# A fused decoder kernel: context attention's scores made in the quantised stage, its softmax in the recurrence's tail

## The chip, the cores and the metric

One NeuronCore of one Trainium2 chip. The metric is device time in microseconds (us), the median of three runs of the whole kernel, which is one launch.

## The reference

A decoder of two layers on x (4 batches, 256 tokens, 256 features), fp32. Each step adds to x what it computes from layernorm(x): softmax attention with 16 heads; a SmoothQuant int8 gated product with operands of each batch; a gated product with 2:4 sparsified activations; a Mamba-like selective scan (states 16, channels 512); the context attention; a mixture of 32 experts. The change touches the context attention. In short, for each batch:

```python
query = ctx_1024 @ Wq.T + bq            # (256, 128), from an input, not from x
key   = ctx_1024 @ Wk.T + bk
energy = query @ key.T                  # (256, 256)
attention = softmax(energy, axis=-1)
x = x + layernorm(x) @ attention.T
```

The scores depend on inputs alone. Only the last line needs x as the selective scan leaves it.

## The kernel before

Every engine has its own program, written out by hand in program order, and waits on semaphores. A stage is one or two blocks; at the end of a block all engines wait for each other. The stages in order: attention, quantised, sparse, scan_inputs and scan (the recurrence), context_attention, experts. x stays in SBUF throughout (nm.X), its norm in nm.XN, the transposed norm in nm.xnT.

**quantised.** Four batches are four lanes, each with two PSUM banks, K[l][0] and K[l][1]. Loops run over the lanes step by step: TensorE's transposes and products (lines 910 to 954), ScalarE's scalings, roundings and silus (964 to 1008), VectorE's maxima, clips and dequantisations (1015 to 1082). K[l][1] holds the gate and up product (930) until VectorE has read it (1044, 1046; semaphore ud_r), and is used again only for the last product (954). After the silus (986) ScalarE waits for the second smoothing scales (990), and TensorE for the operands scaled by them (938). Here nm.xnT is read last at 964, early in the stage.

**sparse.** TensorE takes the normed x straight from PSUM; nm.xnT is written near the end (nm.second). SP has no work in the block.

**scan.** 64 units k (4 batches, 4 channel groups, 4 quarters of the states); four units are a slot. For a unit ScalarE makes decays, TensorE inputs, VectorE scans (1871), GpSimd the product with C (1839), TensorE the sums over the states (1933); per slot ScalarE copies half of the sums (1811, `parts`), TensorE adds them (1941) and VectorE gates (1855, `gated`). After batch 3 come its output product (1948), its two additions (1861) and the norm's statistics (160). SP loads the diagonal matrices of B and the rows of C, the last of them as

```python
for m in range(3, 2 * B):
    b, half = (m - 3) // 2, (m - 3) % 2
    if half and b + 2 < B:
        eng.wait_ge(u_r, (b + 1) * KE * NQ)
        keep.load_m(eng, b + 2)
    eng.wait_ge(p_r, (b * KE + KE - 1) * NQ + 2 * half + 2)
    keep.load_c(eng, m)
```

**context_attention.** TensorE: projections (2014), scores (2020), transposes of the normed x (255), transposes of the probabilities (2028), the attention product (2037). ScalarE: biased copies of the projections (2046, Identity), exponentials with their sums (2051), then copies of the transposed norm (263) and of the transposed probabilities (2056). VectorE: aggregates of the norm (169), maxima (2063), the normed x (175), reciprocals of the sums (2069), probabilities (2072), then additions to x and the next norm. GpSimd: the norm's rstd (191, 193).

## Time and profile before

| what | us |
|---|---|
| median of 3 runs (lowest, highest) | 840.87 (840.38, 841.74) |
| the profiled execution, its own time | 839.56 |
| its span in the trace | 837.8 |
| TensorE busy | 730.3 (87%) |
| VectorE busy | 533.3 (64%) |
| ScalarE busy | 418.2 (50%) |
| GpSimd busy | 339.1 (40%) |
| mean granted clock of TensorE, share of full | 0.937 |

Busy time is summed over the span; matmuls are pipelined, so their durations overlap and start-to-start distances say more. PEld is the weight load of TensorE, DVE is VectorE, ACT ScalarE, POOL GpSimd, SP the engine that issues the DMAs. A q behind an engine's name means its sequencer. Times of the trace count from the span's start; the recurrence ends and the context stage begins near 553, the experts begin near 579.

### The profile page before, as it was taken

Reading aid. Unit: us, or ns where it says so; the run is one execution under the profiler, and the core shown is the slowest. Engines: PE = TensorE matmul, PEld = TensorE weight load, DVE = VectorE, ACT = ScalarE, POOL = GpSimd, SP = SyncE. Lnnn points to the kernel's source line nnn. Section 1 sums busy time; section 2 is a strip of 40 time slices with the busy share of each in tenths; the row PEclk is TensorE's granted clock in tenths of the full one; section 3 lists DMA queues with packets and bytes.
Section 4 is the critical chain, followed back from the end, with each engine's and each line's share of the span. In section 5 each row is a group of like instructions: output and inputs, shape, how many; then the busy total and the mean of one; then the engine's idle time right before and its main releaser. Section 6 shows DMA issues by size and latency. Waiting matters only on the chain. (4 is left out here: it accounts for less than half of the span.)

```text
span 837.8 us, 14687 instructions
## 1 busy us (share of the span) xinstructions
PE 730.3 (87%) x5232; PEld 584.6 (70%) x5232; DVE 533.3 (64%) x1061; ACT 418.2 (50%) x865; POOL 339.1 (40%) x238
## 2 busy tenths in 40 slices
PE   5889998554999679729999999987899999999997
PEld 4667776353888655226777777756788888888886
DVE  5755554756677687549999999856534444444443
ACT  3534454674354155668777777443433333333331
POOL 2610030311044412109998989821133333333432
PEclk9989999676899879958999999999799999999999
DMA  9940000000000000566261701001133434334311
GB/s 330 346 167 2 1 2 2 0 2 0 1 1 1 1 1 1 107 114 141 43 160 35 169 23 31 1 1 58 57 102 108 111 103 116 108 111 110 109 44 51
DMA packets 32132, 60.09 MB, mean 72 GB/s; under 512 B 11147, under 2 KB 20619, under 8 KB 30924
## 3 DMA queue, kind: packets, MB, share of 16 engines
q1 hardware_dynamic: 32076, 59.35, 25.5%
q8 instruction: 34, 0.56, 0.3%
q14 instruction: 22, 0.18, 0.1%
HBM read 57.96 MB, written 9.78 MB: 81 GB/s over the span
## 5 line engine op out<-in xcount | busy, mean ns | idle before, releaser
L1871 DVE TENSOR_TENSOR_SCAN m_h<-m_decay,m_u 128x256 f32<-128x256 f32 x256 | 152.3, 665 | 13.3 <-ACT m_decay L1803 8.0
L1803 ACT ACTIVATE m_decay<-m_deltaT,m_A 128x256 f32<-128x256 f32 x256 | 109.1, 497 | 39.4 <-DVE m_h L1871 39.3
L2193 POOL TENSOR_TENSOR e_act<-e_gated,e_share_rows 128x512 f32<-128x512 f32 x48 | 78.8, 1643 | 121.8 <-DVE e_gated L2362 121.8
L1839 POOL TENSOR_TENSOR m_h<-m_h,m_C 128x1024 f32<-128x1024 f32 x48 | 113.4, 2384 | 34.2 <-DVE m_h L1871 34.2
L2362 DVE TENSOR_TENSOR e_gated<-e_silu,e_up 128x512 f32<-128x512 f32 x56 | 38.5, 688 | 108.4 <-ACT e_silu L2327 81.4
L1908 PE MATMUL m_u<-m_b_diag,m_dxT 128*128 128x256 f32 x512 | 82.2, 306 | 5.9 <-PEq L1264 4.0
L2327 ACT ACTIVATE e_silu<-e_gate 128x512 f32<-128x512 f32 x56 | 33.6, 600 | 101.8 <-PE e_gate L280 101.8
L1908 PEld LDWEIGHTS m_u<-m_b_diag,m_dxT 128*128 128x128 f32 x512 | 69.4, 198 | 18.4 <-issue 13.5
L1933 PE MATMUL m_y<-m_h,identity 64*64 64x256 f32 x512 | 69.6, 392 | 0.3 <-ACT m_y_crossed_sb L1811 0.2
L1933 PE MATMUL m_y_crossed<-m_h,identity 64*64 64x256 f32 x512 | 69.6, 392 | 0.0
L280 PE MATMUL e_out<-e_weights_high,e_act_high 128*128 128x256 f32 x224 | 63.5, 283 | 0.8 <-DVE e_act_low L2398 0.8
L280 PE MATMUL e_out<-e_weights_high,e_act_low 128*128 128x256 f32 x224 | 63.5, 283 | 0.0
L280 PE MATMUL e_out<-e_weights_low,e_act_high 128*128 128x256 f32 x224 | 63.5, 283 | 0.0
L670 DVE TENSOR_REDUCE a_neg_max<-a_scores 128x2 f32<-128x512 f32 x64 | 41.2, 686 | 25.5 <-PE a_scores L497 25.5
L2284 ACT ACTIVATE e_weights_high<-e_weights 128x768 fp32r<-128x768 f32 x28 | 23.7, 846 | 56.9 <-PE e_out L280 43.2
L280 PE MATMUL e_gate<-e_x_high,e_weights_high 128*128 128x512 f32 x112 | 45.1, 403 | 2.9 <-DVE e_weights_low L2354 2.9
L2354 DVE TENSOR_TENSOR e_weights_low<-e_weights,e_weights_high 128x768 fp32r<-128x768 f32 x28 | 27.2, 972 | 31.2 <-ACT e_weights_high L2284 31.2
L1122 POOL TENSOR_TENSOR s_kept_low<-s_kept,s_kept_high 128x512 fp32r<-128x512 f32 x16 | 25.2, 1606 | 50.4 <-ACT s_kept_high L1177 50.4
L1933 PEld LDWEIGHTS m_y<-m_h,identity 64*64 64x64 f32 x512 | 30.7, 133 | 21.2 <-issue 4.3
L280 PEld LDWEIGHTS e_out<-e_weights_high,e_act_high 128*128 128x128 f32 x224 | 43.0, 192 | 3.4 <-DVE e_act_low L2398 1.3
L280 PE MATMUL e_gate<-e_x_low,e_weights_high 128*128 128x512 f32 x112 | 44.7, 399 | 0.0
L280 PE MATMUL e_up<-e_x_high,e_weights_high 128*128 128x512 f32 x112 | 44.5, 398 | 0.0
(371 smaller groups left out, 1908.0 us busy)
## 6 DMA issues: line engine op xcount, KB each, us to landing
e_weights<-in_experts SPq DMA_DIRECT2D x28, 384.0 KB, 4.2
diag_scratch<-in_zeros SPq DMA_DIRECT2D x8, 1025.0 KB, 24.2
m_b_diag<-diag_scratch SPq DMA_DIRECT2D x32, 256.0 KB, 10.4
m_C<-c_scratch SPq DMA_DIRECT2D x6, 1024.0 KB, 9.6
e_share_rows<-share_scratch SPq DMA_DIRECT2D x16, 384.0 KB, 3.8
e_share_rows<-share_scratch SPq DMA_DIRECT2D x16, 256.0 KB, 3.9
m_wide<-c_scratch SPq DMA_DIRECT2D x2, 1024.0 KB, 11.9
e_share_rows<-share_scratch SPq DMA_DIRECT2D x16, 128.0 KB, 3.3
```

What stands on the lines that cost most here:

```text
L280: mm = eng.matmul(out, a, b, start=(start and s == 0), stop=(stop and s == len(parts) - 1), skip_group_check=True)
L670: op = eng.tensor_reduce(nmax[:, step % 2, :, 32 * (2 * pair + a)], SC[:, a * 512:(a + 1) * 512].rearrange("p (h t) -> p h t", h=TT), AX.X ...
L1122: eng.tensor_tensor(HL[:, q % 2, j, :], HS[:, j, :], HH[:, q % 2, j, :].bitcast(F32), ALU.subtract).then_inc(hl_r, 1)
L1803: a = eng.activation(dec[:, k % ND, n, :], keep.delta[:, e, b * S:(b + 1) * S], ACT.Exp, scale=keep.A[:, s:s + 1])
L1839: eng.tensor_tensor(hb[:, k % NB, :, :], hb[:, k % NB, :, :], keep.C[m % 3][:, q % 2, :, :], ALU.mult).then_inc(p_r, 1)
L1871: h = eng.tensor_tensor_scan(hb[:, k % NB, n, :], dec[:, k % ND, n, :], inputs[:, n, :], 0.0, ALU.mult, ALU.add)
L1908: mm = eng.matmul(U[k % 2][:, t * TB * NN:(t + 1) * TB * NN], ST[:, e, t, a, :], M[:, b % 2, q, t, :], start=(a == 0), stop=(a == 1))
L1933: mm = eng.matmul(bank[out, 0:S], nm.ident[rows, rows], hb[rows, k % NB, n, :], start=(q == 0 and n == 1), stop=(q == NQ - 1 and n == NN - ...
L2193: eng.tensor_tensor(AC[:, h, :], GU[:, h, :], rows, ALU.mult).then_inc(ac_r.sem, 1)
L2327: eng.activation(SG[:, u % 2, :], GP[u % 2][:, :], ACT.Silu).then_inc(si.sem, 1)
L2354: eng.tensor_tensor(WL[:, r % RING, :], W[:, r % RING, :], WH[:, r % RING, :].bitcast(F32), ALU.subtract)\
L2362: eng.tensor_tensor(GU[:, u % 2, :], SG[:, u % 2, :], UP[u % 2][:, :], ALU.mult).then_inc(gu_r.sem, 1)
```

## The change

- In quantised, after the gate and up products, TensorE makes the context attention's projections and scores in K[l][1]. ScalarE copies the projections with their biases into a part of Q1; VectorE copies the scores to nm.xnT, the first after the second scales, the others between the clips. The last product waits for that copy.
- In sparse, SP stores these scores (1 MB) to DRAM at the block's start; nm.second waits for it.
- In scan, SP loads them back into keep.S, the x2 columns of batches 0 and 1, once the sums of slot 7 are made. In the tail VectorE makes the maxima, and the statistics and aggregates of batches 0 to 2; GpSimd makes their rstd; ScalarE makes the exponentials (into the gate columns of batches 0 and 1) and, after VectorE's reciprocals, scales them. VectorE's probabilities of line 2072 become these ScalarE instructions.
- context_attention keeps the transposes of the probabilities, now first on TensorE and ScalarE, then the norm's transposes, batch 3's aggregate and rstd, and the product.
- The context stage runs inside the buffers of the recurrence, which stay allocated. Three small tiles (maxima, sums, reciprocals) are added to them.

The diff, cut to its core:

```diff
@@ quantised @@
+        qk, qkT = w["x_qk"][0], Q1[:, :, 2:4, :]
+        kept = nm.xnT[:, :, :].rearrange("p k (b f) -> p (k b) f", b=2)
+        qk_ps, qk_sb, energy_ps, kept_r = (nm.sems.new(f"c_{n}") for n in ("qk_ps", "qk_sb", "energy_ps", "energy_sb"))
...
+            eng.wait_ge(w["ctxT"][1], 16)
+            eng.wait_ge(w["x_qk"][1], 16)
+            for l in lanes:
+                ud_r.of(eng, l, 0)
+                for n in range(2):
+                    mm = eng.matmul(K[l][1][:, n * S:(n + 1) * S], qk[:, n * P:(n + 1) * P], ctxT[:, l, :], start=True, stop=True)
+                mm.then_inc(qk_ps, 1)
+            for l in lanes:
+                eng.wait_ge(qk_sb, 2 * l + 2)
+                for h in range(TT):
+                    mm = eng.matmul(K[l][1][:, h * S:(h + 1) * S], qkT[:, l, 0, h * P:(h + 1) * P], qkT[:, l, 1, :],
+                                    start=True, stop=True)
+                mm.then_inc(energy_ps, 1)
...
-                ud_r.of(eng, l, 0)
+                eng.wait_ge(kept_r, l + 1)
...
+                eng.wait_ge(qk_ps, l + 1)
+                for n in range(2):
+                    eng.activation(qkT[:, l, n, :], K[l][1][:, n * S:(n + 1) * S], ACT.Identity,
+                                   bias=qk[:, 2 * P + n:2 * P + n + 1]).then_inc(qk_sb, 1)
...
+            def keep_scores(l):
+
+                eng.wait_ge(energy_ps, l + 1)
+                eng.tensor_scalar(kept[:, l, :], K[l][1][:, :], 1.0, None, ALU.mult).then_inc(kept_r, 1)
+
+            keep_scores(0)
...
+                if l:
+                    keep_scores(l)
...
@@ sparse @@
+        @block.sync
+        def _(eng):
+            eng.dma_start(scores.dram, nm.xnT[:, :, :].rearrange("p k (b f) -> p (k b) f", b=2)).then_inc(scores.out, 16)
...
+            eng.wait_ge(scores.out, 16)
...
@@ Keep @@
+        self.nmax, self.sums, self.rs = (sb(f"c_{n}", [P, B, TT]) for n in ("neg_max", "sums", "rsums"))
+        self.S = self.x2[:, :, 0:TT * S]
+        self.E = self.gate[:, :, 0:TT * S]
...
@@ scan @@
+                if m == 6:
+                    eng.wait_ge(y_r, 2 * KE * NQ)
+                    eng.wait_ge(scores.out, 16)
+                    eng.dma_start(keep.S, scores.dram).then_inc(scores.back, 16)
...
+            def exps(b):
+
+                eng.wait_ge(mx, b + 1)
+                for h in range(TT):
+                    eng.activation(keep.E[:, b, h * S:(h + 1) * S], keep.S[:, b, h * S:(h + 1) * S], ACT.Exp,
+                                   bias=keep.nmax[:, b, h:h + 1], accum_out=keep.sums[:, b, h:h + 1]).then_inc(ex, 1)
+
             parts(SLOTS - 2)
+            exps(0)
+            exps(1)
             parts(SLOTS - 1)
+            exps(2)
+            exps(3)
+            for b in range(B):
+                eng.wait_ge(rs_r, b + 1)
+                for h in range(TT):
+                    eng.activation(keep.S[:, b, h * S:(h + 1) * S], keep.E[:, b, h * S:(h + 1) * S], ACT.Copy,
+                                   scale=keep.rs[:, b, h:h + 1])
...
+            for b in range(B - 1):
+                nm.rstd_of(eng, 4, b)
...
-            gated(SLOTS - 2)
-            gated(SLOTS - 1)
-            for b in range(B - 1):
+            def maximum(b):
+                eng.tensor_reduce(keep.nmax[:, b, :], keep.S[:, b, :].rearrange("p (h t) -> p h t", h=TT), AX.X, ALU.max,
+                                  negate=True).then_inc(mx, 1)
+
+            def normed(b):
                 eng.wait_ge(x_r, TT * (b + 1))
                 nm.statistics(eng, 4, b)
+                nm.aggregate(eng, 4, b)
+
+            eng.wait_ge(scores.back, 16)
+            maximum(0)
+            maximum(1)
+            gated(SLOTS - 2)
+            maximum(2)
+            maximum(3)
+            normed(0)
+            gated(SLOTS - 1)
+            normed(1)
+            normed(2)
+            for b in range(B):
+                eng.wait_ge(ex, TT * (b + 1))
+                eng.reciprocal(keep.rs[:, b, :], keep.sums[:, b, :]).then_inc(rs_r, 1)
...
@@ context_attention @@
-            nm.gpsimd(eng, 4)
+            nm.rstd_of(eng, 4, B - 1)
...
-            eng.wait_ge(w["ctxT"][1], 16)
-            eng.wait_ge(w["x_qk"][1], 16)
             for b in range(B):
-                for n in range(2):
-                    mm = eng.matmul(BANK[b][:, n * S:(n + 1) * S], qk[:, n * P:(n + 1) * P], w["ctxT"][0][:, b, :],
-                                    start=True, stop=True)
-                mm.then_inc(q_ps, 1)
-            for b in range(B):
-                eng.wait_ge(qk_sb, 2 * b + 2)
-                for h in range(TT):
-                    mm = eng.matmul(BANK[b][:, h * S:(h + 1) * S], qkT[:, b, 0, h * P:(h + 1) * P], qkT[:, b, 1, :],
-                                    start=True, stop=True)
-                mm.then_inc(e_ps, 1)
-            nm.tensor(eng, 4, LN)
-            for b in range(B):
-                eng.wait_ge(an_r, TT * (b + 1))
                 for h in range(TT):
                     for k in range(KD):
                         mm = eng.transpose(BANK[b][:, k * S + h * P:k * S + (h + 1) * P], AN[:, b, h, k * P:(k + 1) * P],
                                            nm.ident[:, :])
                 mm.then_inc(t_ps, 1)
+            nm.tensor(eng, 4, LN)
             eng.wait_ge(nm.xnT_ready, 5 * B)
             for b in range(B):
                 eng.wait_ge(at_sb, b + 1)
...
         @block.scalar
         def _(eng):
             for b in range(B):
-                eng.wait_ge(q_ps, b + 1)
-                for n in range(2):
-                    eng.activation(qkT[:, b, n, :], BANK[b][:, n * S:(n + 1) * S], ACT.Identity,
-                                   bias=qk[:, 2 * P + n:2 * P + n + 1]).then_inc(qk_sb, 1)
-            for b in range(B):
-                eng.wait_ge(mx, b + 1)
-                for h in range(TT):
-                    eng.activation(E[:, b, h, :], BANK[b][:, h * S:(h + 1) * S], ACT.Exp, bias=nmax[:, b, h:h + 1],
-                                   accum_out=sums[:, b, h:h + 1]).then_inc(ex, 1)
-            nm.scalar(eng, 4, LN)
-            for b in range(B):
                 eng.wait_ge(t_ps, b + 1)
                 eng.activation(AT[:, b, :, :], BANK[b][:, :].rearrange("p (k t) -> p k t", k=KD), ACT.Copy).then_inc(at_sb, 1)
+            nm.scalar(eng, 4, LN)
 
         @block.vector
         def _(eng):
-            def maxima():
-                for b in range(B):
-                    eng.wait_ge(e_ps, b + 1)
-                    eng.tensor_reduce(nmax[:, b, :], BANK[b][:, :].rearrange("p (h t) -> p h t", h=TT), AX.X, ALU.max,
-                                      negate=True).then_inc(mx, 1)
-
-            nm.vector(eng, 4, beside=maxima)
+            nm.aggregate(eng, 4, B - 1)
             for b in range(B):
-                eng.wait_ge(ex, TT * (b + 1))
-                eng.reciprocal(rs[:, b, :], sums[:, b, :]).then_inc(rs_r, 1)
-                eng.wait_ge(rs_r, b + 1)
-                for h in range(TT):
-                    eng.tensor_scalar(AN[:, b, h, :], E[:, b, h, :], rs[:, b, h:h + 1], None, ALU.mult).then_inc(an_r, 1)
```

## Rows read from the trace of the kernel before

**Rows 1.** Chain of waits from 520 us on, its first DMA: start us, us, what
```profile
578.69 3.15 DMA e_weights<-in_experts
```

**Rows 2.** Timeline, end of the recurrence: start us, us, engine, line, what xcount [idle before <-releaser]
```profile
538.77 4.72 DVE L1871 TENSOR_TENSOR_SCAN m_h<-m_decay,m_u 128x256 f32<-128x256 f32 x8
...
545.00 0.42 DVE L1855 TENSOR_TENSOR xnT<-m_y,m_gateT 128x256 f32<-128x256 f32 x1 [1.51 <-PE m_y L1941]
...
547.13 0.38 ACT L1811 ACTIVATE m_y_crossed_sb<-m_y_crossed 128x256 f32<-128x256 f32 x1 [4.86 <-PE m_y_crossed L1933]
...
548.17 3.62 PE L1948 MATMUL m_u<-m_out,xnT 128*128 128x256 f32 x16
...
548.37 0.42 DVE L1855 TENSOR_TENSOR xnT<-m_y,m_gateT 128x256 f32<-128x256 f32 x1 [2.94 <-PE m_y L1941]
...
548.71 2.05 DVE L160 BATCH_NORM_STATS2 ln_stats<-X 128x6 f32<-128x256 f32 x6
...
551.39 0.85 DVE L1861 TENSOR_TENSOR X<-X,m_u 128x256 f32<-128x256 f32 x2 [0.63 <-PE m_u L1948]
...
552.28 0.75 DVE L160 BATCH_NORM_STATS2 ln_stats<-X 128x6 f32<-128x256 f32 x2
```

**Rows 3.** Timeline, context stage up to its attention product
```profile
553.35 0.64 DVE L169 BATCH_NORM_AGGREGATE ln_mean_var<-ln_stats 128x2 f32<-128x6 f32 x8 [0.32 <-PEq L1749]
...
553.50 3.69 PE L2014 MATMUL c_bank<-ctxT,x_qk 128*128 128x256 f32 x16 [1.72 <-PEq L1749]
...
554.64 3.43 ACT L2046 ACTIVATE c_qkT<-c_bank,x_qk 128x256 f32<-128x256 f32 x8 [7.12 <-PE c_bank L2014]
...
557.03 3.62 PE L2020 MATMUL c_bank<-c_qkT 128*128 128x256 f32 x16
...
562.77 1.25 ACT L263 ACTIVATE xnT<-c_ln 128x512 f32<-128x512 f32 x2 [0.19 <-PE c_ln L255]
...
564.74 2.83 PE L2028 MATMUL c_bank<-identity,c_probs 128*128 128x128 f32 x16
...
565.43 2.77 ACT L2056 ACTIVATE c_probsT<-c_bank 128x512 f32<-128x512 f32 x4
...
567.40 7.07 PE L2037 MATMUL c_bank<-c_probsT,xnT 128*128 128x256 f32 x32
```

**Rows 4.** Exponentials and maxima of the context stage: count, duration ns min/median/max, first and last start
```profile
L2051 ACT ACTIVATE c_exp<-c_bank,c_neg_max x8: 466/480/504, 558.8 to 562.0; 128x256 f32<-128x256 f32 x8
...
L2063 DVE TENSOR_REDUCE c_neg_max<-c_bank x4: 691/692/693, 558.1 to 560.7; 128x2 f32<-128x512 f32 x4
```

**Rows 5.** Timeline, quantised stage: its table load, and what follows the holes
```profile
155.76 1.28 ACT L241 ACT_TABLE_LOAD   x1
...
185.07 0.51 ACT L990 ACTIVATE q_scaled<-f_up,q_rs 128x256 f32<-128x256 f32 x1 [4.79 <-DVE q_rs L1062]
...
186.03 3.67 PE L938 MATMUL q_k<-identity,q_scaled 128*128 128x128 f32 x16 [6.95 <-ACT q_scaled L991]
...
187.19 0.69 DVE L1065 TENSOR_REDUCE q_row_amax<-q_k 128x4 f32<-128x512 f32 x1 [1.40 <-PE q_k L938]
...
192.73 0.43 DVE L1074 TENSOR_SCALAR q_clipped<-q_shifted 128x512 f32<-128x512 f32 x1 [0.78 <-ACT q_shifted L997]
...
197.31 0.88 DVE L1079 SCALAR_TENSOR_TENSOR q_scaled<-q_k,q_scale,q_x_scale_row 128x256 f32<-128x256 f32 x2 [2.55 <-PE q_k L954]
```

**Rows 6.** Windows of 1 us (engines busy, granted clock, DMA share, GB/s), and transposes at half clock
```profile
552.00:553.00 1.00, 0.00 (x0) 0.00 (x0) 0.97 (x3) 0.00 (x0) 0.00 (x0) 1.00 0.00 0
...
184.00:185.00 1.00, 0.00 (x0) 0.00 (x0) 0.90 (x6) 0.00 (x0) 0.48 (x2) 0.50 0.03 8
...
581.75 1.06 PE L210 MATMUL e_up<-identity,XN 128*128 128x128 f32 x4
```

**Rows 7.** SP's last C loads, and all C loads (KB each, median us to landing)
```profile
464.41 34.40 SPq L1691 DMA_DIRECT2D m_C<-c_scratch  x2
...
m_C<-c_scratch SPq DMA_DIRECT2D x6, 1024.0 KB, 9.6
```

More of the change, by code:

```diff
@@ L842, in _, with quantised @@
             keep_xoT(B - 1)
-def quantised(nc, nm, w, dram):
+def quantised(nc, nm, w, dram, scores):
     with ExitStack() as ctx:
@@ L1085, in _, with sparse @@
                 nm.aggregate(eng, 2, l)
-def sparse(nc, nm, w, dram):
+def sparse(nc, nm, w, dram, scores):
     with ExitStack() as ctx:
@@ L1657, in write, with __init__ @@
                .then_inc(self.written, 16)
+class Scores:
+    def __init__(self, nc):
+        self.dram = nc.dram_tensor("scores_scratch", (P, B, TT * S), F32, kind="Internal").ap()
+        self.out = nc.alloc_semaphore("c_scores_out")
+        self.back = nc.alloc_semaphore("c_scores_back")
 class Keep:
-    def __init__(self, ctx, nc, nm, w, diag):
-        self.nm, self.diag = nm, diag
+    def __init__(self, ctx, nc, nm, w, diag, scores):
+        self.nm, self.diag, self.scores = nm, diag, scores
         sb, _ = buffers(ctx, nc)
@@ L1757, in scan @@
         ST = keep.ST
+        scores = keep.scores
         yT = nm.xnT[:, :, :].rearrange("p r (e t) -> p r e t", e=KE)
@@ L1971, in _, with scan_and_context @@
                 out_product(B - 1, h, LAST_O[h], range(KE - 1, KE))
-def selective_scan(nc, nm, w, dram, diag):
+def scan_and_context(nc, nm, w, dram, diag, scores):
     with ExitStack() as ctx:
-        keep = Keep(ctx, nc, nm, w, diag)
+        keep = Keep(ctx, nc, nm, w, diag, scores)
         scan_inputs(nc, nm, w, dram, keep)
@@ L1979, in selective_scan, with context_attention @@
         scan(nc, nm, w, dram, keep)
[L1983 removed]
+        nm.sems.next_phase()
+        context_attention(nc, nm, w, dram, keep)
+def context_attention(nc, nm, w, dram, keep):
     with ExitStack() as ctx:
         sb, ps = buffers(ctx, nc)
[L1989 to L1991 removed]
+        AN = keep.S.rearrange("p b (h t) -> p b h t", h=TT)
         AT = sb("c_probsT", [P, B, KD, S])
@@ L2426, in build @@
         late = weights(ctx, nc, LATE)
-        diag = Diagonals(nc)
+        diag, scores = Diagonals(nc), Scores(nc)
         with ExitStack() as parts:
@@ L2436, in build @@
                 if upto > 1:
-                    quantised(nc, nm, w, dram)
+                    quantised(nc, nm, w, dram, scores)
                     nm.sems.next_phase()
             if upto > 2:
-                sparse(nc, nm, split, dram)
+                sparse(nc, nm, split, dram, scores)
                 nm.sems.next_phase()
         for phase in PHASES[:max(upto - 3, 0)]:
-            phase(nc, nm, late, dram, *([out] if phase is experts else [diag] if phase is selective_scan else []))
+            phase(nc, nm, late, dram, *([out] if phase is experts else [diag, scores]))
             nm.sems.next_phase()
-PHASES = (selective_scan, context_attention, experts)
+PHASES = (scan_and_context, experts)
 def layout(i):
```

12 lines of the change are left out of this document (4 added, 8 removed).

## The prediction

> **What bounds the kernel now.** I read the chain of waits first. It ends in the experts stage and goes back only to that stage's first DMA [rows 1], so it is silent about what lies ahead: there the stages follow one another with all engines held at each block's end, and a stage is worth what its own last engine does. I therefore read the timeline around the two stages that change, then windows for the granted clock.
>
> The recurrence's tail [rows 2]: VectorE's last scans end at 543.49; then it waits 1.51 us, gates slot 14, waits 2.94 us, gates slot 15 at 548.37. TensorE sets this pace: last sums, then ScalarE's copy at 547.13, then the output products of batch 3 (16 instructions in 3.62 us from 548.17), then VectorE's two additions and statistics, ending at 552.28 + 0.75 = 553.03. The next block's first instruction starts at 553.35: a block end costs 0.32 us. So the tail holds idle time on VectorE and ScalarE, and none on TensorE until 551.8.
>
> The context stage [rows 3] is a chain of short steps: projections, biased copies, scores, maxima, exponentials, norm of all batches, then transposed norms, probabilities, transposed probabilities. The attention product starts only at 567.40, which is 14.05 us after the stage's first instruction. From there to the experts' first DMA [rows 1] are 11.29 us that the change leaves as they are.
>
> The quantised stage [rows 5]: TensorE stands idle for 6.95 us ahead of its transposes at 186.03, ScalarE 4.79 us before 185.07, VectorE 1.40 us before 187.19, 0.78 us before 192.73 and 2.55 us before 197.31. These are the holes into which the scores are put.
>
> **Part 1: scores in the quantised stage.** Added on TensorE: 16 projection and 16 score matmul instructions. Their rows are 3.69 us and 3.62 us for 16, or 0.22 us from start to start, 7.1 us in all [rows 3]. Their banks are free in the order in which VectorE finishes with each lane; TensorE is done there at 179.1 (186.03 less 6.95), so 179.1 + 7.1 = 186.2 plus a tail of 0.2. The transposes of line 938 then come up to 0.4 us later than 186.03, but on a full clock, where four of them deliver sooner: 16 take 2.83 us at full clock [rows 3], four take 1.06 us at half [rows 6], some 0.4 us more than the 0.7 us of four at full clock. I cost it at 0. What hides it is the 6.95 us hole; without it the 7.1 us would be paid whole. ScalarE's 8 biased copies take 3.43 us [rows 3]; they follow its silus (which end at 185.07 less 4.79, 180.3) and the projections, and end near 183.8, ahead of 185.07: 0. Queued behind them are the scaled operands of lane 0; slack 1.3 us. VectorE gets four 128x512 copies from PSUM, each bounded by the 0.69 us of the reduction of that shape [rows 4] and, below, by nothing. The first goes into the 1.40 us hole (scores of lane 0 are there by 183.8), the second into 0.78 us, the last before 2.55 us: 0. The third has the like hole of the next lane.
>
> ScalarE's Identity has so far followed Exp, with no table load between [rows 3]. Here it follows Silu, which no row shows. From below 0. From above a load at the copies and a reload for the next stage's silu, 1.28 us each [rows 5]: the first fits ScalarE's slack of 1.3 us, the second is paid. I take 0, as the nearest row has no load, and keep 1.3 for the range. The Trainium skill ("ScalarE: Activation LUTs", section "Table sets: the hidden batching unit") says that cheap functions, identity among them, are in every set, and puts a switch of set at some 2.66 us; by it the cost is 0, and if its list failed for silu the sum would be 2.7 us poorer.
>
> **Part 2: the way through DRAM.** SP stores 1 MB at the start of the sparse stage, which has no other transfer of its own, and loads it back in the recurrence, behind the load of C rows at 464.41 [rows 7]. A 1 MB load of C lands in 9.6 us in the median [rows 7]. The new load also waits for sums of slot 7, a few units later; queued behind it on SP is only the last C load, issued by 498.8 (464.41 + 34.40). Even at twice or three times that, scores are back by about 490, 50 us ahead of VectorE's wait. Cost 0; the same bound above if it landed late is a rival below.
>
> **Part 3: softmax and norms in the tail.** VectorE: two maxima of 0.69 us from 543.5 end at 544.9, before slot 14's gate at 545.00; two more after it end at 546.8; the norm of batch 0 (two statistics at 0.34 us from 2.05 us for six, two aggregates, 0.95 us in all) ends at 547.8, before 548.37. The statistics were there before; they only move. After slot 15's gate: norms of batches 1 and 2 to 550.7, four reciprocals to 551.2 (small operations on rows of few elements, about 0.1 us apart), and the addition at 551.39 is not late. Slacks are 0.1, 0.5 and 0.2 us; should one fail, each costs its own excess. ScalarE: exponentials 0.46 us each [rows 4], batches 0 and 1 from 544.2 to 546.1, ahead of 547.13; batches 2 and 3 by 549.4. Then its eight scalings wait for the reciprocals (first at 550.95). At the rate of the biased copies of the same shape, 3.43 us for 8, they end at 554.4. This is 1.37 us behind VectorE's 553.03, and all of it is on the path: the block cannot end before. **Cost: +1.37 us**; the next stage starts at 554.72. GpSimd has nothing there since its last product ended, so three batches' rstd are free.
>
> **Part 4: the context stage.** What is left ahead of the attention product: 16 transposes of the probabilities, first copy 0.69 us after them (564.74 to 565.43), four copies in 2.77 us, four norm copies at 1.25 us for two [rows 3]; ScalarE is the bound, since VectorE needs 2.7 us and one batch's rstd 1 us beside it. 0.15 + 0.69 + 2.77 + 2.50 + about 0.1 for the turn to TensorE = 6.2 us instead of 14.05. **Gain: 7.85 us.** Late next are those ScalarE copies.
>
> **The clock.** TensorE's granted clock stays 1.00 (2.4 GHz) in the microsecond 552 to 553, in a gap of 1.7 us, and is 0.50 (1.2 GHz) at 184 to 185, after 5 us of idleness [rows 6]. The changed gap, 551.8 to 554.8, is 3 us: between the two. At full clock the cost is 0. At half, a group of four transposes takes 1.06 us, of which I let 0.2 lie beside the next group's start, so groups come 0.86 us apart in place of ScalarE's 0.69: the first copy is 0.45 us later, the last of four norms is ready 1.6 us later. I take the middle, **+0.8 us**, as the gap is midway between the rows, and keep 0 and 1.6. The Trainium skill ("TensorE: Matmul & The Clock Gate", section "What's actually happening") says that the throttled state is the default and activity releases it; by it the extra matmuls of part 1 would also keep the quantised stage's transposes at full clock, for which the sum allows nothing beyond part 1.
>
> **Sum.** -7.85 + 1.37 + 0.8 = -5.7 us. The profiled execution took 839.56 us, 1.76 more than its span of 837.8, and would become 833.9; the median of the runs is 840.87, 1.31 above it, so I forecast 840.87 - 5.7 = **835.2 us**. About 0.2% (1.7 us) is what a measurement can tell from no change.
>
> **Rivals.**
> - **The attention product starts at half clock.** The stretch ahead of it has gaps on TensorE while ScalarE copies. Price: the first batch's 8 instructions take 3.5 us instead of 1.8; afterwards VectorE's additions hide it. -5.7 + 1.7 = -4.0: **836.9 us**. For: the new gaps. Against: 567.40 begins at full clock now, after similar gaps. 14%.
> - **Quantised stage at half clock (slower).** Place: lines 930 to 938. If TensorE drops to half at 179, its 32 new instructions take 13.8 us, not 7.1, and line 938 starts at 192.9 in place of 186.0. Price +6.9: **842.1 us**, above before. It decides once the new block takes over 12.6 us. Against: the clock fell only after idleness, which the new work fills. 4%, most of which stays short of the whole price; a further 2% I give to anything worse.
> - **Scores land late**, so VectorE stands at its wait ahead of slot 14's gate. Up to 544.3 nothing is lost, then each us costs one, and at 550.0 the gain is gone: **840.9 us**, and slower after. Against: 50 us of lead. 2%.
> - **The change does not shorten the stage**, because the norm or ScalarE's copies already set 567.40 and the scores ran beside them. For: four norm copies and four copies of probabilities, 5.3 us, stand ahead of it in both kernels [rows 3]. Against: the 9.3 us from 553.50 to the first of them are projections, scores and exponentials, which leave. It would give what is left of -5.7 after a gain of 5 us less: **840.2 us**. 3%.
>
> **How the numbers follow.** The forecast has 75%. Its own spread: clock 0 to 1.6, up to 0.6 us gained if the quantised stage's later transposes run at full clock, 0 to 1.3 for the table. Best: -7.85 + 1.37 - 0.6 = -7.1, with 0.7 us for the base's own runs: 833.1. Upwards the first rival with clock 1.6 and half a table load: -7.85 + 1.37 + 1.6 + 1.7 + 0.6 = -2.6: 838.2. Left out: the last three rivals and the far ends, under 2 in 10. Faster: 75 + 14 and 2 of those partial = 91%; same 6%; slower 3%.
>
> **What would show it.** TensorE has no hole between 179 and 186, line 938's first transpose starts within 0.5 us of before, and the sparse stage starts within 0.5 us. Last scan to the recurrence's block end grows by 1.4 us, ended by ScalarE's scalings. No VectorE wait at the scores. Context's first instruction to the attention product: 6 to 8 us. It is wrong if the scalings cost more, if gates of slots 14 and 15 come later than 1.5 and 4.9 us after the last scan, or if the quantised stage is longer.

## The result, and the profile after

| | before | after |
|---|---|---|
| median of 6 runs each, taken side by side, us (lowest, highest) | 840.87 (837.36, 841.74) | 832.07 (829.43, 834.42) |
| ratio, 95% interval | | 0.9894 (0.9872 to 0.9916) |
| profiled execution, its span, its granted clock | 839.56, 837.8, 0.937 | 831.45, 829.7, 0.940 |
| taken once more, with the last experiments: median of 21 and of 10 runs | 840.78 (834.39, 843.54) | 833.14 (829.77, 834.40) |
| ratio there | | 0.9916 (0.9892 to 0.9941) |

The kernel is faster by 8.8 us in the first set of runs and by 7.6 in the later one (7.1 by its ratio). 5.7 were forecast, and 832.07 lies 1.03 us below the range. The two profiled spans differ by 8.1 us, and by stages:

| from, to (us) | before | after | difference |
|---|---|---|---|
| start to the sparse stage's first instruction | 208.88 | 208.70 | -0.18 |
| to the first scan | 164.61 | 165.23 | +0.62 |
| to the last copy of `parts`, slot 15 | 173.64 | 172.75 | -0.89 |
| to the context stage's first instruction | 6.22 | 7.07 | +0.85 |
| to the attention product | 14.05 | 5.17 | -8.88 |
| to the experts' first DMA | 11.29 | 11.38 | +0.09 |
| to the end | 259.1 | 259.4 | +0.3 |

The rows in which the change shows its effect give -0.18 + 0.85 - 8.88 + 0.09 = -8.1. The other three add up to 0.03:

- +0.62: nearly all of it lies in the sparse stage, where the new store runs: 83.2 us before, 83.8 after. It isn't the store's price as far as the profiles tell: the same kernel has 82.7 in after_again, and scores_only, which has no store, 82.6.
- -0.89: the 173.64 stems from half clock (0.50) at 378 to 384 us, where the kernel after has 1.00. Of the twelve kernels below ten have 172.8 there, and the two with 173.6 have such a stretch too.
- +0.3: this row goes with how long TensorE stands at half clock at the experts' start, and differs from profile to profile; see before_warm.

```profile
378.00:382.00 4.00, 3.67 (x16) 3.19 (x15) 4.00 (x8) 4.00 (x11) 4.00 (x4) 0.50 0.83 133
...
378.00:382.00 4.00, 2.80 (x20) 2.36 (x21) 4.00 (x8) 4.00 (x11) 4.00 (x4) 1.00 1.06 117
```

(Windows before, then after, in the columns of [rows 6].) The attention stage, which nothing here touches, ends anywhere from 147.0 to 153.4 us in the fourteen profiles, so kernels are compared by distances between events and not by times from the start.

First the timeline of the recurrence's tail, which answers to [rows 2].

```profile
543.62 0.51 ACT L1885 ACTIVATE m_gateT<-m_x2T,c_neg_max 128x256 f32<-128x256 f32 x1 [1.83 <-DVE c_neg_max L1955]
...
544.53 0.42 DVE L1926 TENSOR_TENSOR xnT<-m_y,m_gateT 128x256 f32<-128x256 f32 x1 [0.34 <-PE m_y L2029]
...
546.68 0.38 ACT L1864 ACTIVATE m_y_crossed_sb<-m_y_crossed 128x256 f32<-128x256 f32 x1 [0.98 <-PE m_y_crossed L2021]
...
547.92 0.42 DVE L1926 TENSOR_TENSOR xnT<-m_y,m_gateT 128x256 f32<-128x256 f32 x1 [0.91 <-PE m_y L2029]
...
549.99 0.32 DVE L1975 RECIPROCAL c_rsums<-c_sums 128x2 f32<-128x2 f32 x4
550.16 3.30 ACT L1897 ACTIVATE m_x2T<-m_gateT,c_rsums 128x256 f32<-128x256 f32 x8 [1.13 <-DVE c_rsums L1975]
...
551.83 0.75 DVE L160 BATCH_NORM_STATS2 ln_stats<-X 128x6 f32<-128x256 f32 x2
```

Slot 15's gate comes 1.24 us after ScalarE's copy, as before (548.37 - 547.13): the new work did not delay the recurrence's last slot. VectorE's end, 551.83 + 0.75 = 552.58, isn't the block's any more. ScalarE's last scaling, 550.16 + 3.30 = 553.46, is, and the next block starts at 553.75. Note [1.13 <-DVE c_rsums]: the scalings stood for a reciprocal that VectorE makes behind its norms.

The context stage, which answers to [rows 3]:

```profile
553.75 1.94 PE L2098 MATMUL c_bank<-identity,m_x2T 128*128 128x128 f32 x16 [2.41 <-PEq L1796]
...
554.41 2.06 ACT L2116 ACTIVATE c_probsT<-c_bank 128x512 f32<-128x512 f32 x4 [0.96 <-PE c_bank L2098]
...
555.52 1.04 PE L255 MATMUL c_ln<-identity,XN 128*128 128x128 f32 x8
556.34 1.12 ACT L263 ACTIVATE xnT<-c_ln 128x512 f32<-128x512 f32 x2
557.11 1.12 PE L255 MATMUL c_ln<-identity,XN 128*128 128x128 f32 x8 [0.55 <-ACT xnT L263]
557.77 1.09 ACT L263 ACTIVATE xnT<-c_ln 128x512 f32<-128x512 f32 x2 [0.32 <-PE c_ln L255]
558.92 3.29 PE L2108 MATMUL c_bank<-c_probsT,xnT 128*128 128x256 f32 x14 [0.69 <-ACT xnT L263]
```

Sixteen transposes take 1.94 us and not 2.83; four copies of probabilities take 2.06 and not 2.77. From then on TensorE and ScalarE hand two banks to and fro.

The quantised stage, which answers to [rows 5], with its new work:

```profile
177.86 3.69 PE L941 MATMUL q_k<-ctxT,x_qk 128*128 128x256 f32 x16 [0.40 <-DVE f_gate L1067]
...
179.71 0.42 ACT L1002 ACTIVATE f_up<-f_gate 128x256 f32<-128x256 f32 x1 [0.37 <-DVE f_gate L1065]
...
180.03 3.01 ACT L1006 ACTIVATE q_shifted<-q_k,x_qk 128x256 f32<-128x256 f32 x8
...
181.39 3.62 PE L946 MATMUL q_k<-q_shifted 128*128 128x256 f32 x16
...
185.07 0.51 ACT L1011 ACTIVATE q_scaled<-f_up,q_rs 128x256 f32<-128x256 f32 x1 [2.03 <-DVE q_rs L1083]
...
185.70 0.67 DVE L1088 TENSOR_SCALAR xnT<-q_k 128x512 f32<-128x512 f32 x1
...
186.03 3.05 PE L954 MATMUL q_k<-identity,q_scaled 128*128 128x128 f32 x16 [1.03 <-ACT q_scaled L1012]
...
186.73 0.69 DVE L1093 TENSOR_REDUCE q_row_amax<-q_k 128x4 f32<-128x512 f32 x1 [0.35 <-PE q_k L954]
```

The new products start at 177.86, 1.2 us ahead of the forecast's 179.1. TensorE's hole of 6.95 us has shrunk to 1.03 and line 954 (938 before) starts at the same 186.03. The row maxima start 0.46 us earlier (186.73, 187.19 before). No table load stands between the silu at 179.71 and the copies at 180.03.

Last the granted clock, in the columns of [rows 6]:

```profile
186.00:187.00 1.00, 0.83 (x6) 0.59 (x7) 0.65 (x2) 1.00 (x3) 0.00 (x0) 1.00 0.05 16
...
552.00:553.00 1.00, 0.00 (x0) 0.00 (x0) 0.58 (x2) 1.00 (x4) 0.00 (x0) 1.00 0.00 0
...
554.00:556.00 2.00, 2.00 (x21) 2.00 (x20) 2.00 (x7) 1.59 (x4) 1.14 (x2) 1.00 0.00 0
...
570.00:575.00 5.00, 3.87 (x18) 3.53 (x18) 1.56 (x3) 1.67 (x3) 0.13 (x2) 0.50 0.67 235
575.00:580.00 5.00, 5.00 (x25) 5.00 (x25) 2.90 (x5) 3.64 (x7) 0.00 (x0) 0.50 0.00 1
```

1.00 (2.4 GHz) holds in the quantised stage, through the tail's gap and in the context stage. It falls to 0.50 (1.2 GHz) at the experts' start and stays there to 587. The kernel before falls at that place too (579 to 583 and 586 to 593 us), with full clock between:

```profile
580.00:585.00 5.00, 4.46 (x28) 3.98 (x26) 1.65 (x2) 3.07 (x6) 0.00 (x0) 0.72 0.60 224
585.00:590.00 5.00, 4.93 (x25) 4.53 (x25) 3.09 (x9) 3.07 (x11) 0.00 (x0) 0.62 0.00 0
```

### The profile page after: what moved, and what is told of

The parts are those of the page before. It is cut to its first block and busy times, and to the rows that moved or that the text cites. A ratio compares the mean times of both kernels' runs of the same rounds, so it can differ in the third digit from the quotient of the medians.

```text
span 829.7 us, 14694 instructions
## 1 busy us (share of the span) xinstructions
PE 727.1 (88%) x5232; PEld 582.6 (70%) x5232; DVE 532.9 (64%) x1057; ACT 420.4 (51%) x873; POOL 338.9 (41%) x238
## 5 line engine op out<-in xcount | busy, mean ns | idle before, releaser
L1996 PE MATMUL m_u<-m_b_diag,m_dxT 128*128 128x256 f32 x512 | 80.5, 301 | 7.2 <-PEq L1299 4.0
L800 ACT ACTIVATE a_probsT<-a_scoresT 128x512 f32<-128x512 f32 x64 | 34.8, 595 | 19.3 <-PE a_scoresT L525 19.3
```

The source lines that it names most:

```text
L800: eng.activation(PT[:, step % 2, j, :, :], ST[u % 3][:, :].rearrange("p (c t) -> p c t", c=TT), ACT.Exp).then_inc(ex_r, 1)
L1996: mm = eng.matmul(U[k % 2][:, t * TB * NN:(t + 1) * TB * NN], ST[:, e, t, a, :], M[:, b % 2, q, t, :], start=(a == 0), stop=(a == 1))
```

## The experiments

All changes are made to the kernel after, but in two kernels (scores_only, before_warm) that are built on the one before. The stage numbers come from each kernel's own profile. The runs come from two chips and three sets, in which the kernel before had medians of 840.45 (early_sums, norm_in_context, scores_only, warm_end), 841.97 (softmax_in_context, two_copiers, warm_router, late_back) and 840.78 us (the other four); so across sets ratios compare and medians don't. Most intervals are wider than the 1 to 2 us that an experiment is worth; the readings below rest on the stages. In the diffs, `...` marks lines left out.

| kernel | median us (runs) | ratio to before, 95% | last copy to context | to the product | first DMA to end |
|---|---|---|---|---|---|
| early_sums | 830.39 (6) | 0.9883 (0.9846 to 0.9920) | 6.22 | 5.17 | 259.4 |
| norm_in_context | 833.66 (10) | 0.9925 (0.9906 to 0.9945) | 6.67 | 6.59 | 257.3 |
| scores_only | 839.19 (10) | 0.9993 (0.9961 to 1.0025) | 6.22 | 14.06 | 257.2 |
| warm_end | 831.86 (4) | 0.9883 (0.9827 to 0.9938) | 7.07 | 5.17 | 258.6 |
| softmax_in_context | 838.53 (10) | 0.9975 (0.9954 to 0.9996) | 6.22 | 12.54 | 259.3 |
| two_copiers | 830.73 (4) | 0.9886 (0.9853 to 0.9919) | 6.21 | 5.20 | 259.2 |
| warm_router | 826.71 (4) | 0.9832 (0.9778 to 0.9887) | 6.22 | 5.17 | 256.8 |
| late_back | 834.82 (1) | one run | 7.06 | 5.17 | 261.3 |
| four_banks | 828.58 (2) | 0.9872 (0.9808 to 0.9935) | 6.22 | 4.52 | 260.2 |
| before_warm | 837.53 (12) | 0.9971 (0.9948 to 0.9994) | 6.22 | 14.05 | 256.7 |
| all_best | 827.93 (6) | 0.9869 (0.9822 to 0.9915) | 6.22 | 4.51 | 256.5 |
| after_again | 833.14 (10) | 0.9916 (0.9892 to 0.9941) | 7.07 | 5.17 | 260.9 |

**early_sums.** The reciprocals are made ahead of the norms that they stood behind.

```diff
+            def rsum(b):
+                eng.wait_ge(ex, TT * (b + 1))
+                eng.reciprocal(keep.rs[:, b, :], keep.sums[:, b, :]).then_inc(rs_r, 1)
...
             maximum(3)
+            rsum(0)
+            rsum(1)
             normed(0)
             gated(SLOTS - 1)
             normed(1)
+            rsum(2)
+            rsum(3)
             normed(2)
-            for b in range(B):
-                eng.wait_ge(ex, TT * (b + 1))
-                eng.reciprocal(keep.rs[:, b, :], keep.sums[:, b, :]).then_inc(rs_r, 1)
```

> The changed kernel with VectorE's four reciprocals moved: those of batches 0 and 1 before the norm of batch 0, those of batches 2 and 3 before the norm of batch 2. Theory A (the tail's block ends 0.9 us after VectorE's last statistics only because ScalarE's eight scalings start late, at the reciprocals): the scalings start when the last exponential ends (about 549.0 where the output-product copy is at 546.7), end about 552.3, before VectorE's 552.6; from that copy (line 1864) to the context stage's first instruction 6.2 us as before the change, not 7.07, and the kernel is 0.8 to 0.9 us faster than the changed one. Rival (ScalarE's own work, not the wait, sets it): the stretch stays at 7.0 to 7.1 us.

Scalings and the context stage's start, whose copy of slot 15 stood at 543.62:

```profile
545.87 3.29 ACT L1897 ACTIVATE m_x2T<-m_gateT,c_rsums 128x256 f32<-128x256 f32 x8
...
549.84 1.94 PE L2103 MATMUL c_bank<-identity,m_x2T 128*128 128x128 f32 x16 [1.57 <-PEq L1796]
```

The scalings start 2.25 us after the copy, with no idle time before them, instead of 3.48; the block's end is set by VectorE again, 6.22 us after the copy as in the kernel before. The whole +0.85 us of the tail was this wait.

**norm_in_context.** Aggregates and rstd of batches 0 to 2 go back to the context block.

```diff
@@ tail, VectorE and GpSimd @@
                 nm.statistics(eng, 4, b)
-                nm.aggregate(eng, 4, b)
-            for b in range(B - 1):
-                nm.rstd_of(eng, 4, b)
@@ context @@
-            nm.rstd_of(eng, 4, B - 1)
-            nm.aggregate(eng, 4, B - 1)
+            for b in range(B):
+                nm.rstd_of(eng, 4, b)
+            for b in range(B):
+                nm.aggregate(eng, 4, b)
```

> The changed kernel with the aggregates and the rstd of batches 0 to 2 back in the context stage; only their statistics stay in the tail. Theory A (ScalarE's transposed copies set the context stage, the norm runs beside them): GpSimd's four rstd take 1.0 us each, so batch 3 is normed 5.4 us after the stage's start; first instruction to attention product grows from 5.17 to 6.3 to 6.8 us, while the tail gets 0.5 to 0.9 us shorter since the reciprocals no longer wait for aggregates: 0.3 to 1.1 us slower in all than the changed kernel. Rival (the norm begun early is what shortens the stage): 8 us or more, at least 2 us slower in all.

The product comes 6.59 us after the stage's start, 1.42 later, as expected, and the tail is 0.40 shorter (0.5 to 0.9 were expected), as the reciprocals are no longer behind the aggregates. The early norms are worth 1.0 us net.

**scores_only.** The kernel before with part 1 alone: the scores are made and copied to nm.xnT, and nobody uses them; the context stage makes its own.

> The kernel before with part 1 alone: scores are made and copied in the quantised stage and used by nobody; the context stage is that of before. Theory A (the holes hide it, and it keeps TensorE at full clock there): line 938's transposes start at 186.0 and the sparse stage's first instruction is within 0.3 us of before, sooner rather than later; total within 0.2% of before. Rival (it costs where the trace of the changed kernel hides it, or it gains through the clock more than the 0.2 us seen): sparse stage starts 0.5 us or more away.

From line 938's start to the sparse stage pass 22.73 us (22.85 before, 22.67 after), and the ratio's interval holds 1. Part 1 costs nothing that these runs could show.

**warm_end.** Sixteen matmul instructions behind the attention product whose result is never read.

```diff
                 mm.then_inc(o_ps, 1)
+            for n in range(8):
+                eng.matmul(LN[0][:, 0:S], nm.ident[:, :], AT[:, n % B, 0, :], start=True, stop=True)
```

> The changed kernel with 16 more matmul instructions (3.6 us, results unused) on TensorE after the attention product, where it stands idle for 4.8 us ahead of the experts' transposes. Theory A (what differs from run to run and what the experts' start loses is the half clock after that idleness): the four groups of transposes run at full clock, 0.43 us apart and not 0.86, the router's products end 1 to 3 us sooner, total 1 to 5 us faster than the changed kernel. Rival (the clock falls in the router's short products anyway, or these products do not set the pace): within 0.5 us of the changed kernel. The block's end is not later, since GpSimd's last rstd ends 3.9 us after TensorE.

The experts' transposes ran at full clock, 0.43 us apart (575.03 - 574.60). TensorE then stood idle for 1.98 us, resumed with the router's products at 577.62, and the clock fell under these:

```profile
577.00:578.00 1.00, 0.38 (x4) 0.41 (x4) 0.96 (x1) 0.97 (x2) 0.00 (x0) 1.00 0.76 304
578.00:579.00 1.00, 0.99 (x8) 0.88 (x8) 0.69 (x1) 0.97 (x3) 0.00 (x0) 0.92 0.02 6
579.00:580.00 1.00, 1.00 (x6) 1.00 (x6) 0.69 (x1) 0.97 (x3) 0.00 (x0) 0.50 0.00 0
```

So the fillers moved the half clock and did not remove it, as the rival had it. The total agrees with the rival as well: 831.86 us beside 832.07 and 833.14 for the kernel after, where the theory had 1 to 5 us.

**softmax_in_context.** Maxima, exponentials, reciprocals and scalings move from the tail to the head of the context block, and the transposes wait for the scalings.

```diff
@@ tail, ScalarE @@
             parts(SLOTS - 2)
-            exps(0)
-            exps(1)
             parts(SLOTS - 1)
-            exps(2)
-            exps(3)
...
@@ context, TensorE @@
             for b in range(B):
+                eng.wait_ge(an_r, TT * (b + 1))
@@ context, ScalarE @@
+            for b in range(B):
+                exps(b)
+            for b in range(B):
+                eng.wait_ge(rs_r, b + 1)
...
@@ context, VectorE @@
+            for b in range(B):
+                maximum(b)
             nm.aggregate(eng, 4, B - 1)
+            for b in range(B):
+                eng.wait_ge(ex, TT * (b + 1))
+                eng.reciprocal(keep.rs[:, b, :], keep.sums[:, b, :]).then_inc(rs_r, 1)
```

> The changed kernel with maxima, exponentials, reciprocals and scalings back in the context stage, made from the scores loaded to SBUF; scores and early norm as changed. Theory A (the chain that left the context stage is above all the softmax, and it is hidden in the tail): first instruction to attention product 12 to 13 us (0.7 for the first maximum, 3.9 for eight exponentials, 3.3 for the scalings, 2.1 and 2.2 for the copies) instead of 5.17; from the last output-product copy to the context stage's first instruction 6.2 us instead of 7.07; in all 6 to 7 us slower than the changed kernel, still 1 to 2.5 us faster than before. Rival (making the scores elsewhere is what pays, the softmax ran beside other work): product after 9 us or less.

```profile
554.21 3.29 ACT L2100 ACTIVATE m_x2T<-m_gateT,c_rsums 128x256 f32<-128x256 f32 x8
...
555.15 3.68 PE L2072 MATMUL c_bank<-identity,m_x2T 128*128 128x128 f32 x16 [7.18 <-ACT m_x2T L2100]
```

The product is 12.54 us away instead of 5.17, the tail 0.85 shorter: softmax in the tail is worth 7.37 - 0.85 = 6.5 us. By the runs the two kernels are 5.4 us apart (838.53 and 833.14, from two sets), where 6 to 7 were expected. The remaining 14.05 - 12.54 = 1.5 us belong to the rest of the change together: scores made elsewhere, early norms, scaling on ScalarE. What the scores alone give isn't shown. This is also where the clock does fall: 4 to 5 us into TensorE's 7.18 us of idleness (547.97 to 555.15) it reads 0.68 (552 to 553), then 0.50, and the sixteen transposes take 3.68 us. Here that cost nothing: ScalarE, busy with its scalings, starts on their copies only at 557.40.

**two_copiers.** On top of early_sums, VectorE copies the transposed norms of batches 1 and 3, ScalarE those of 0 and 2.

```diff
@@ TensorE @@
-            nm.tensor(eng, 4, LN)
-            eng.wait_ge(nm.xnT_ready, 5 * B)
+            for b in range(B):
+                if b >= 2:
+                    eng.wait_ge(half_r[b % 2], 1)
+                nm.turn(eng, 4, b, LN[b % 2])
...
@@ ScalarE @@
-            nm.scalar(eng, 4, LN)
+            for b in (0, 2):
+                eng.wait_ge(nm.turned, 4 * B + b + 1)
+                eng.activation(nm.xnT[:, :, b * S:(b + 1) * S], LN[0][:, :].rearrange("p (k t) -> p k t", k=KD),
+                               ACT.Copy).then_inc(half_r[0], 1)
...
@@ VectorE @@
+            for b in (1, 3):
+                eng.wait_ge(nm.turned, 4 * B + b + 1)
+                eng.tensor_scalar(nm.xnT[:, :, b * S:(b + 1) * S], LN[1][:, :].rearrange("p (k t) -> p k t", k=KD), 1.0, None,
+                                  ALU.mult).then_inc(half_r[1], 1)
```

> The kernel of early_sums with two of the context stage's four copies of the transposed norm (batches 1 and 3) made by VectorE, which has finished its normed x by then. Theory A (ScalarE's eight copies from PSUM at 0.5 to 0.56 us each are what is late next in the context stage): first instruction to attention product 4.2 to 4.7 us instead of 5.17. Rival (TensorE's transposes, or batch 3's norm, set it): 5.0 us or more.

```profile
554.98 1.04 PE L210 MATMUL c_ln<-identity,XN 128*128 128x128 f32 x8
555.79 0.63 ACT L2129 ACTIVATE xnT<-c_ln 128x512 f32<-128x512 f32 x1
556.05 0.69 DVE L2140 TENSOR_SCALAR xnT<-c_ln 128x512 f32<-128x512 f32 x1
...
556.48 1.09 PE L210 MATMUL c_ln<-identity,XN 128*128 128x128 f32 x8 [0.46 <-ACT xnT L2129]
557.17 0.60 ACT L2129 ACTIVATE xnT<-c_ln 128x512 f32<-128x512 f32 x1 [0.75 <-PE c_ln L210]
```

5.20 us, no gain, a miss. The transposes of batch 2 wait for the copy of batch 0, whoever copies batch 1: [0.46 <-ACT xnT]. A second copier did not help with two banks.

**four_banks.** two_copiers with a bank of its own for each batch.

```diff
-        LN = [ps(f"c_ln{n}") for n in range(2)]
+        LN = [ps(f"c_ln{n}") for n in range(B)]
-                if b >= 2:
-                    eng.wait_ge(half_r[b % 2], 1)
-                nm.turn(eng, 4, b, LN[b % 2])
+                nm.turn(eng, 4, b, LN[b])
...
```

> The kernel of two_copiers with a PSUM bank of its own for each batch's transposed norm, so that no transposes wait for a copy. Theory (what is late next in the context stage is the hand-over of the two banks: copy of batch 0, transposes of batch 2, copy of batch 2): first instruction to attention product 4.2 to 4.5 us instead of 5.20, and no wait of TensorE between its 32 transposes longer than 0.1 us. Rival (the copies themselves set it, whichever engine makes them): 4.9 us or more.

```profile
554.89 1.91 PE L210 MATMUL c_ln<-identity,XN 128*128 128x128 f32 x16
555.70 1.29 ACT L2127 ACTIVATE xnT<-c_ln 128x512 f32<-128x512 f32 x2
555.96 0.69 DVE L2138 TENSOR_SCALAR xnT<-c_ln 128x512 f32<-128x512 f32 x1
...
556.84 0.69 DVE L2138 TENSOR_SCALAR xnT<-c_ln 128x512 f32<-128x512 f32 x1 [0.18 <-PE c_ln L210]
```

All sixteen transposes run through, and the product comes at 4.52, 0.68 us less than with two banks and the same copiers (4.2 to 4.5 were expected). The hand-over of banks was what stood last. Now TensorE's transposes stand there: they run without a hole to 554.89 + 1.91 = 556.80, VectorE has to wait for the last of them, and its copy of batch 3 ends at 557.53, 0.1 us ahead of the product. Four banks with ScalarE as the only copier were not run, so how the gain divides between banks and copier stays open.

**late_back.** The scores are read back behind the last load of C (`m == 7` in place of `m == 6`).

> The changed kernel with the read-back of the scores issued behind the last load of C rows, 33 us later than in the changed kernel. Theory A (the round trip through DRAM has tens of us of lead): issued near 498, landed by 515, no wait of VectorE ahead of its first maximum, last C load not later, recurrence 172.7 to 173.7 us as in the other runs. Rival (the lead is used up by the queue): VectorE's first maximum late, or GpSimd waits for C.

The load is issued at 499.9 us in place of 465.6, lands 11.6 us later, at 511.5, and nobody waits for it. From the recurrence's first scan the issue is 32.9 us later than in the kernel after. Tail and product are as there. One run; its 834.82 has a granted clock of 0.936, and after's run at 0.938 took 832.97.

**warm_router.** early_sums with fillers after the product, behind the experts' transposes and ahead of the router's products of each batch (results unused).

```diff
+            def fill(n, b):
+                for _ in range(n):
+                    eng.matmul(OUT[1][:, 0:S], nm.ident[:, :], nm.XN[:, b, 0, :], start=True, stop=True, skip_group_check=True)
+            fill(4, 0)
             for t in range(NT):
+                if t and t % TT == 0:
+                    fill(2, t // TT)
```

> The kernel of early_sums with warm_end's 16 unused matmul instructions, and 14 more in the experts' first products: 8 behind the transposes, where TensorE waited 2.0 us, and 2 times 2 to 4 ahead of each later batch of the router's products. Theory A (the clock fell there because TensorE stood idle; held up, the router's products and the first gates run at full clock): granted clock 1.00 from the context stage to the first gates, the first gate product within 9.0 us of the experts' first DMA (changed kernel 11.2, warm_end 10.4), the rest of the span after it 247 us or less, in all 2 to 5 us faster than early_sums. Rival (the short router products bring the clock down whatever lies between them): half clock there as in warm_end, no gain or a loss of up to 2 us for the extra work.

The clock is 1.00 in every window from 560 to 595 us, and the first gate product comes 11.1 us after the DMA, hardly earlier than after's 11.3 (581.59 - 570.30): the expectation of the gate was missed, as the fillers took the time that the clock gave. Yet DMA to end is 256.8 us in place of 259.4.

**before_warm.** The same fillers, fewer of them in the router, in the kernel before.

> The kernel before with the unused matmul instructions alone: 16 behind the attention product, 8 behind the experts' transposes, 2 ahead of each later batch of router products. Theory A (TensorE's half clock at the experts' start costs 2 to 5 us in either kernel, independent of the change): granted clock 1.00 from the context stage to the experts' first gates, from the experts' first DMA to the end 254 to 257 us instead of 259.1, ratio to before 0.993 to 0.997. Rival (the gain of warm_router came from elsewhere): 258 us or more, ratio 0.998 to 1.002.

The runs put the gain at 0.29% or 2.4 us, with 0.5 to 4.4 us in the interval. The profile has 256.7 us from DMA to end in place of 259.1, but single profiles don't fix the size: scores_only, with the kernel before's experts and no fillers, has 257.2. The row follows the time at half clock from the experts' start to 30 us after their first DMA. With none of it or some 3 us the row is 256.5 to 256.8, with some 10 us it is 257.2 to 258.6, with 14 us 259.1 and 259.2, with 17 us 259.3 to 260.2, with 20 us 260.9 and 261.3.

This also touches the change. The kernel before and scores_only have some 14 and 10 us of half clock there; the kernels with the changed tail or context stage and no fillers have 17 or more, all but norm_in_context (10) and two_copiers (14). With these fillers in both, before_warm and all_best have the same 256.7 and 256.5. So the change may cost a us or two at the experts' start that the forecast did not have. Whether it does, or the profiles merely fell so, isn't shown.

**all_best.** early_sums, four_banks and these fillers together.

> Everything together: the changed kernel with early reciprocals, a bank of its own for each transposed norm and two copiers, and the unused matmul instructions of before_warm. Theory A: the gains add, since they lie in different stretches: 0.85 in the tail, 0.8 in the context stage, 2.5 to 4.5 at the experts' start: 4 to 6 us faster than the changed kernel, ratio to before 0.982 to 0.986; first gate product 9.0 to 9.8 us after the experts' first DMA. Rival (one hides another, or fewer unused instructions let the clock fall): half clock in the experts' first 20 us, 2 us or less faster than the changed kernel.

**after_again** is the kernel after, unchanged, beside it on the same chip.

> The changed kernel once more, with more rounds, for comparison on one chip. Theory A (the change is worth 8.0 us by its stages: context stage 8.9 less, the recurrence's end 0.85 more; the rest of the 8.9 us measured is where TensorE's half clock happened to fall): ratio to before 0.989 to 0.992, last output-product copy to context stage 7.07 us, context to product 5.17, experts' first DMA to the end 257 to 262 us depending on the clock. Rival (something else in the kernel got faster too): ratio below 0.988 and another stage shorter than in every run of before.

all_best's profile has 6.22, 4.51 and 256.5 us where after_again has 7.07, 5.17 and 260.9, so 0.85, 0.66 and 4.4 us come out in the three stages it touches. The last is large because after_again's profile has a long half clock (20 us); against the first profile of the kernel after (259.4) it is 2.9. By the medians it is 5.2 us faster, 827.93 to 833.14, and its ratio of 0.9869 is just outside the 0.982 to 0.986 expected. The intervals of the two (to 0.9915, from 0.9892) overlap slightly: that it beats the kernel after is clear stage by stage and not quite from the run times.

## Why the prediction was right and wrong

**Sign and mechanism: right.** The time went where part 4 put it. The scores' holes held them (part 1), the way through DRAM hid (part 2; in late_back the load started 32.9 us later and was still hidden), and the path moved to ScalarE's scalings at the tail's end (part 3). None of the rivals happened: TensorE's new instructions ran at full clock, no wait stood at the scores, the product began at full clock, the stage did shorten.

**Part 4, ScalarE's copies: the step that failed, by 1.0 us.** It took "four copies in 2.77 us" from [rows 3] as ScalarE's own rate and wrote "ScalarE is the bound". That group was paced by VectorE, whose probabilities it waited for. The rows were there to be read, in the timeline of the kernel before:

```profile
564.06 0.62 DVE L2072 TENSOR_SCALAR c_probs<-c_exp,c_rsums 128x256 f32<-128x256 f32 x2
...
564.79 0.61 DVE L2072 TENSOR_SCALAR c_probs<-c_exp,c_rsums 128x256 f32<-128x256 f32 x2
...
565.51 0.62 DVE L2072 TENSOR_SCALAR c_probs<-c_exp,c_rsums 128x256 f32<-128x256 f32 x2
...
566.18 0.42 PEld L2028 LDWEIGHTS c_bank<-identity,c_probs 128*128 128x128 f32 x4 [0.30 <-DVE c_probs L2072]
...
566.24 0.62 DVE L2072 TENSOR_SCALAR c_probs<-c_exp,c_rsums 128x256 f32<-128x256 f32 x2
```

They start 0.73 us apart, TensorE's transposes wait for them ([0.30 <-DVE c_probs] at 566.18), and the four copies span 2.77. With probabilities already there the four took 2.06, in after as in softmax_in_context.

Term by term: from the first of these copies to the first norm copy pass 556.34 - 554.41 = 1.93 us instead of 2.77, which is 0.84 less. The norm copies take 1.12 + 1.09 instead of 2.50, 0.29 less; but between them ScalarE waits for a bank's new transposes, 0.31 more (the [0.32] at 557.77; four_banks removes it). Start, first copy and turn to TensorE take 0.22 less. Together 1.04 less: 5.17 us and not 6.21.

**Why the result left the range.** Its lower end was made of the clock at 0, 0.6 us of the quantised stage and 0.7 us of the base's runs. It held nothing for parts 3 and 4, whose terms had no lower end because they were taken for rates. The stages give 840.87 - 8.1 = 832.8 us, 0.3 below 833.1; with part 4's copies sized right they would have given 833.8, inside the range as it stood.

**The clock: +0.8 forecast, 0 measured.** The gap was 2.41 us, not 3, and the clock read 1.00 through it in every kernel that keeps it short. The forecast interpolated between a row with 1.7 us of idleness and one with 5; softmax_in_context, with 7.18, shows that the fall exists and how much slower TensorE is then (3.68 us for transposes that take 1.94 at full clock), but no run places the border between.

**Part 3, block end: +1.37 forecast, +0.85 measured.** The mechanism is as forecast, even to the wait for the reciprocals. The scalings started 3.48 us after slot 15's copy (550.16 - 546.68) and not 3.82 (550.95 - 547.13), since the norms of batches 1 and 2 took VectorE 1.73 us (548.26 to 549.99) and not 1.9, with shorter turns before and after them; and the eight took 3.30 us and not 3.43. VectorE's order was also the cure: early_sums takes it all back.

**Part 1: 0 forecast, -0.2 measured.** The table load of 1.28 us did not come. The row shows silu and Identity in turn without a load, and the Trainium skill ("ScalarE: Activation LUTs", section "Table sets: the hidden batching unit"), which says that identity is in every set, is borne out. The clock stayed at 1.00 from 184 to 189 us, where it had been 0.50. The rule of the Trainium skill ("TensorE: Matmul & The Clock Gate", section "What's actually happening"), by which activity releases the throttle, was weighed for exactly this and agrees; the stage gained 0.2 us of the 0.6 that the range allowed. That the clock made this gain is not shown apart from the rest. The forecast's 0.7 us for four transposes at full clock, from [rows 3], was VectorE's pace once more: sixteen take 1.94.

**The sum.** -5.7 - 1.0 - 0.8 - 0.5 - 0.2 = -8.2, against -8.1 in the two profiles. All four errors lie on the same side. A stage sum of -8.1 on 840.87 gives 832.8; the measured 832.07 is 0.7 below, less than the spread of either kernel's runs (4.4 and 5.0 us), and the later set's ratio gives 833.8. Part of 8.8 is thus chance of the runs; which part, the runs do not say.

## What to carry to other kernels

Before a group's duration is used as an engine's rate, look at what lies between its instructions: if another engine's outputs come at the same distance, the group is that engine's and shrinks with it. A term that may be too high needs a lower end as well as an upper. When softmax or norm moves ahead into a stage's tail, put the small operation for which a long chain waits (here four reciprocals) ahead of the ones that nobody waits for yet.

## What the runs showed of the hardware

- The granted clock doesn't go by the gap alone. A gap of 2.41 us left it at 1.00 in the tail; in warm_end it fell after one of 1.98 us, and only some 1.2 us after TensorE had resumed, under the router's products of 33 columns each. In the kernel before it fell at 586.2 us under the same products, which had followed each other since 583.34 with no gap over 0.07 us.
- The run-to-run spread of one kernel goes with the mean granted clock. The six runs of after have 0.934, 0.936, 0.938, 0.940, 0.944 and 0.944, and took 834.42, 832.68, 832.97, 831.45, 829.43 and 829.59 us: some 5 us for 0.01. Changes of 2 us need the stage table, since the medians of few runs hide them.
- ScalarE's copies of 128x512 elements from PSUM followed each other at 0.49 us (2.06 for four) with a duration of 0.60 each in the kernel after, so a count times the duration overstates a run of them.
